# Two-layer MLP with GELU and a 4x4 patch filter: batches of three chunks on four PSUM slots, y transposed from PSUM, and the second bias added with x

**Profiler page.** How to read it: one execution, slowest core, us unless ns; L and a number is a source line. 1 busy time by engine, 2 the same in 40 slices (tenths; PEclk the granted TensorE clock), 3 DMA queues, 4 the chain that set the end, 5 groups by cost and what they waited for, 6 DMA issues and landing times.

```text
span 309.2 us, 5354 instructions; the slowest of 8 cores (308.0 to 309.2 us)
## 1 busy us (share of the span) xinstructions
PE 262.1 (85%) x2172; PEld 132.6 (43%) x2172; DVE 194.0 (63%) x254; ACT 180.2 (58%) x198; POOL 62.4 (20%) x68
## 2 busy tenths in 40 slices
PE   0200067999999999999999999999999999999993
PEld 0000066754444554444455444444444445454542
DVE  0687979875445566544656656666666666667545
ACT  1300000088887888888788866666666667776540
POOL 0100000163232223322223322112222222220000
PEclk9999999999999999999999999999999999999999
DMA  7999999900000000000000035888888788798917
GB/s 178 311 337 343 333 352 306 315 7 2 0 0 2 1 0 2 0 0 2 0 3 1 0 127 154 267 273 270 263 261 259 252 262 263 169 365 216 381 41 273
DMA packets 12552, 50.96 MB, mean 165 GB/s; under 512 B 1392, under 2 KB 1392, under 8 KB 10608
## 3 DMA queue, kind: packets, MB, share of 16 engines
q1 hardware_dynamic: 12384, 50.34, 49.8%
q10 hardware_dynamic: 144, 0.29, 0.4%
HBM read 33.84 MB, written 16.78 MB: 164 GB/s over the span
## 4 chain that ended last, share of the span: by engine, by line
PE 74%; DMA 20%; DVE 3%; issue 1%; SPq 0%; DVEq 0%; ACT 0%
PE yps L462 36%; DMA image<-x 17%; PE hps L441 13%; PE hps L446 9%; PE hps L451 9%; PE hps L481 4%; DMA sums<-xo 3%; PE hps L497 1%; DVE image L373 1%; DVE sums L364 1%; DVE stats L383 1%; PE hps L516 0%; SPq L207 0%; DVE image L357 0%; DVE xl L351 0%
## 5 line engine op out<-in xcount | busy, mean ns | idle before, releaser
L269 ACT ACTIVATE hid<-hps,small 128x1024 f32<-128x1024 f32 x128 | 132.3, 1117 | 53.9 <-PE hps L451 53.9
L462 PE MATMUL yps<-hid,small 128*64 128x512 f32 x512 | 120.0, 601 | 0.0
L357 DVE STREAM_TRANSPOSE image<-ysb 128x512 f32<-128x512 f32 x64 | 66.4, 1065 | 55.5 <-ACT ysb L278 55.3
L261 POOL TENSOR_SCALAR xh<-image,nmean 128x512 fp32r<-128x512 f32 x62 | 60.2, 973 | 155.6 <-PE hps L451 153.8
L278 ACT ACTIVATE ysb<-yps,small 128x512 f32<-128x512 f32 x64 | 44.0, 688 | 53.7 <-PE yps L462 53.1
L462 PEld LDWEIGHTS yps<-hid,small 128*64 128x64 f32 x512 | 32.6, 136 | 67.2 <-issue 50.7
L441 PE MATMUL hps<-xh,w1h 64*128 64x512 f32 x256 | 57.9, 440 | 0.2 <-DVE sums L364 0.2
L451 PE MATMUL hps<-xl,w1h 64*128 64x512 f32 x256 | 52.1, 390 | 0.0
L446 PE MATMUL hps<-xh,w1l 64*128 64x512 f32 x256 | 52.1, 390 | 0.0
L351 DVE SCALAR_TENSOR_TENSOR xl<-image,nmean,xh 128x512 fp32r<-128x512 f32 x64 | 50.8, 832 | 0.7 <-POOL xh L261 0.6
L364 DVE TENSOR_TENSOR sums<-hps,sums 128x1024 f32<-128x1024 f32 x24 | 28.4, 1220 | 32.5 <-PE hps L481 32.2
(11 more groups left out here) (34 smaller groups left out, 35.6 us busy)
## 6 DMA issues: line engine op xcount, KB each, us to landing
image<-x SPq DMA_DIRECT2D x15, 1024.0 KB, 12.3
sums<-xo SPq DMA_DIRECT2D x24, 512.0 KB, 6.0
out<-sums SPq DMA_DIRECT2D x24, 512.0 KB, 5.0
image<-xo SPq DMA_DIRECT2D x8, 512.0 KB, 9.2
out<-image SPq DMA_DIRECT2D x4, 512.0 KB, 6.6
out<-image SPq DMA_DIRECT2D x8, 256.0 KB, 2.8
image<-x SPq DMA_DIRECT2D x1, 512.0 KB, 12.1
image<-x SPq DMA_DIRECT2D x2, 256.0 KB, 8.6
```

Source lines behind the costliest of these rows:

```text
L261: nc.gpsimd.tensor_scalar(xh[:, c % SPLIT], image[:, c], nmean[:], 1.0, ALU.add, ALU.mult).then_inc(high_ready, 1)
L269: nc.scalar.activation(hid[:, u % KEPT], h_of(u), ACT.Gelu, bias=b1[:, u % SETS:u % SETS + 1]).then_inc(gelu_done, 1)
L357: V.transpose(turned(c), ysb[:, c % YS]).then_inc(transposed, 1)
L462: last = T.matmul(yps[i * C:(i + 1) * C, c % TWO], w2[:, m], hid[:, u % KEPT, i], start=m == 0, stop=m == SETS - 1)
```

**Old kernel.**

| | us |
|---|---|
| median of 3 runs | 312.75 (311.83 to 313.19) |
| the profiled execution, its own time | 311.02 |
| its span on the slowest core, by the trace | 309.2 |
| PE (TensorE) busy | 262.1 (85%) |
| DVE (VectorE) busy | 194.0 (63%) |
| ACT (ScalarE) busy | 180.2 (58%) |
| POOL (GpSimd) busy | 62.4 (20%) |

**Computes.**

```python
def _L0_conv_ref(x, w1, b1, w2, b2, cweight):
    P = 4
    h = jnp.einsum('bchw,oc->bohw', x, w1) + b1[None, :, None, None]
    h = jax.nn.gelu(h, approximate=False)
    y = jnp.einsum('bchw,oc->bohw', h, w2) + b2[None, :, None, None]
    b, c, H, W = y.shape
    y = y.reshape(b, c, H // P, P, W // P, P).transpose(0, 2, 4, 3, 5, 1)
    yf = jnp.fft.rfft2(y.astype(jnp.float32), axes=(3, 4), norm='ortho')
    w = cweight[..., 0] + 1j * cweight[..., 1]
    yf = yf * w
    y = jnp.fft.irfft2(yf, s=(P, P), axes=(3, 4), norm='ortho')
    y = y.transpose(0, 5, 1, 3, 2, 4).reshape(b, c, H, W)
    return y.astype(x.dtype)
# _gn: normalization over 32 groups of 2 channels
x = x + _L0_conv_ref(_gn(x), w1, b1, w2, b2, cweight)
```

**Change tried.** The 64 chunks are worked on in 20 batches of three and two batches of two. PSUM becomes four slots of two banks, in an order that rotates from batch to batch; y has no banks of its own and is written to a slot that a unit of the first layer of the same batch has left. VectorE transposes y straight from PSUM, and ScalarE's copy with b2 is gone; b2 times the filter's response at frequency 0 is added per partition when x is added. For that an addition of 1024 columns becomes four of 256, because the channel on a partition changes within the group. The convolution works on 16 chunks at a time from batch 6 on. The rings of `xh` and `xl` grow from four to six chunks, and the additions into the image's own place get semaphores of their own.

```diff
-BATCHES = (32, 16)
+BATCHES = (16, 16, 16)
...
-BURST_PAIRS = range(17, 29)
-SMALL_PAIRS = (29, 30)
-BEHIND = {24: 20, 25: 21, 26: 22, 27: 23, 28: 24, 29: 24, 30: 25, 31: 25}
+MID_BURSTS = {b: k for k, b in enumerate((6, 7, 8, 9, 11, 12, 13, 14, 16, 17, 18, 19))}
+MID_SMALLS = {20: IN_BURSTS, 21: IN_BURSTS + NI}
+BEHIND = {24 + n: 9 + 2 * n for n in range(8)}
...
-COUPLES = CHUNKS // TWO
+THREE = 3
+CHUNKS_OF = [THREE] * 20 + [TWO] * 2
+FIRST_OF = [sum(CHUNKS_OF[:b]) for b in range(len(CHUNKS_OF))]
 UNITS = CHUNKS * SETS
-BATCH = TWO * SETS
-LAG = 2
-SPLIT = 4
-YS = 4
-HS = 3
+SLOTS = 4
 KEPT = 6
+RING_X = 6
...
+def slot_orders():
+    orders = [(0, 1, 2, 3)]
+    for chunks in CHUNKS_OF:
+        o = orders[-1]
+        orders.append((o[1], o[3], o[0], o[2]) if chunks == THREE else (o[3], o[1], o[2], o[0]))
+    return orders
+ORDERS = slot_orders()
+BATCH_OF = [b for b, chunks in enumerate(CHUNKS_OF) for _ in range(chunks)]
...
+        bias = sb("bias", [P, BIASES])
+        scaled = hid[0:CH * FREQS, 0, 0].rearrange("p (l o) -> p l o", o=POS)
...
-        hps = ps("hps", [P, HS, NI, CW])
-        yps = ps("yps", [P, TWO, CW])
+        slots = ps("slots", [P, SLOTS, NI, CW])
...
-            return hps[:, u % HS]
-        def z_of(n, j):
-            return h_of(BATCH * j + 1 + n % NI)
+            b = BATCH_OF[u // SETS]
+            return slots[:, ORDERS[b][(u - SETS * FIRST_OF[b]) % SLOTS]]
+        def y_of(c):
+            b = BATCH_OF[c]
+            return slots[:, ORDERS[b][2 if CHUNKS_OF[b] == THREE else 0], (c - FIRST_OF[b]) % TWO]
+        def z_of(n, b):
+            return slots[:, ORDERS[b + 1][1 + n % NI]]
         def z_of_step(n, step):
             k = (STEPPED * (n - FIRST_LAST) + step) % STEP_BANKS
-            return (hps[:, 0], hps[:, 1], hps[:, 2], yps[:])[k][:, :, 0:CW // STEPPED]
+            return slots[:, ORDERS[-1][k], :, 0:CW // STEPPED]
...
+            nc.gpsimd.tensor_tensor(bias[:], b2, dc, ALU.mult).then_inc(bias_ready, 1)
...
-            pool.wait_ge(high_ready, TWO)
-            for c in range(TWO, CHUNKS):
-                if c >= SPLIT:
-                    pool.wait_ge(mm1_done, SETS * (c - SPLIT + 1))
-                nc.gpsimd.tensor_scalar(xh[:, c % SPLIT], image[:, c], nmean[:], 1.0,
+            pool.wait_ge(high_ready, THREE)
+            for c in range(THREE, CHUNKS):
+                if c >= RING_X:
+                    pool.wait_ge(mm1_done, SETS * (c - RING_X + 1))
+                nc.gpsimd.tensor_scalar(xh[:, c % RING_X], image[:, c], nmean[:], 1.0,
...
-            def copy_y(c):
-                act.wait_ge(mm2_done, c + 1)
-                if c >= YS:
-                    act.wait_ge(transposed, c - YS + 1)
-                nc.scalar.activation(ysb[:, c % YS], yps[:, c % TWO], ACT.Identity,
-                                     bias=b2[:, 0:1]).then_inc(ycopied, 1)
...
-            for j in range(COUPLES):
-                if j:
-                    copy_y(TWO * j - 2)
-                for u in range(BATCH * j, BATCH * (j + 1)):
-                    gelu(u)
-                if j:
-                    copy_y(TWO * j - 1)
-            for c in range(CHUNKS - TWO, CHUNKS):
-                copy_y(c)
+            for u in range(UNITS):
+                gelu(u)
...
             def transpose(c):
-                dve.wait_ge(ycopied, c + 1)
-                V.transpose(turned(c), ysb[:, c % YS]).then_inc(transposed, 1)
-            def add_x(n, j):
-                dve.wait_ge(z_ready, n // NI + 1 if n < IN_BURSTS else n + 1 - IN_BURSTS // NI)
+                dve.wait_ge(mm2_done, c + 1)
+                V.transpose(turned(c), y_of(c)).then_inc(transposed, 1)
+            def add_x_burst(n, b):
+                dve.wait_ge(z_ready, n // NI + 1)
                 dve.wait_ge(xo_in[n % SUMS], 16 * (n // SUMS + 1))
-                part = sum_of(n)
-                V.tensor_tensor(part, z_of(n, j), part, ALU.add).then_inc(z_added, 1)
+                _, _, cl, fours = BURSTS[n // NI]
+                for ch in range(CH):
+                    for m in range(fours):
+                        of = slice(m * CW // fours, (m + 1) * CW // fours)
+                        at = CH * cl // QUARTERS + fours * ch + m
+                        part = sum_of(n)[:, ch, of]
+                        last = V.scalar_tensor_tensor(part, z_of(n, b)[:, ch, of], bias[:, at:at + 1], part,
+                                                      ALU.add, ALU.add)
+                last.then_inc(z_added, 1)
+            def small_bias(cl, m):
+                at = CH * CL // QUARTERS + cl // HALVES + m
+                return bias[:, at:at + 1]
+            def add_x_small(n, b):
+                dve.wait_ge(z_ready, n + 1 - IN_BURSTS // NI)
+                dve.wait_ge(xo_late[n - IN_BURSTS], 16)
+                _, cl = SMALLS[n - IN_BURSTS]
+                for m in range(PART // HALVES):
+                    of = slice(m * N, (m + 1) * N)
+                    part = sum_of(n)[:, :, of]
+                    last = V.scalar_tensor_tensor(part, z_of(n, b)[:, :, of], small_bias(cl, m), part, ALU.add, ALU.add)
+                last.then_inc(z_added, 1)
...
-                    V.tensor_tensor(part, z_of_step(n, step), part, ALU.add).then_inc(z_added, 1)
+                    whole = sum_of(n)[:, step].rearrange("p (i w) -> p i w", i=NI)
+                    for m in range(PART // HALVES // STEPPED):
+                        of = slice(m * N, (m + 1) * N)
+                        part = whole[:, :, of]
+                        last = V.scalar_tensor_tensor(part, z_of_step(n, step)[:, :, of],
+                                                      small_bias(cl, step * (PART // HALVES // STEPPED) + m), part,
+                                                      ALU.add, ALU.add)
+                    last.then_inc(z_added, 1)
...
+            for c in range(1, THREE):
+                split_high(c)
+                split_low(c)
+            dve.wait_ge(bias_ready, 1)
+            for b, first in enumerate(FIRST_OF):
+                if b:
+                    transpose(first - 1)
+                if b + 1 < len(CHUNKS_OF):
+                    for c in range(FIRST_OF[b + 1], FIRST_OF[b + 1] + CHUNKS_OF[b + 1]):
                         split_low(c)
-                if j in BURST_PAIRS:
-                    for n in range(NI * BURST_PAIRS.index(j), NI * (BURST_PAIRS.index(j) + 1)):
-                        add_x(n, j)
-                if j in SMALL_PAIRS:
-                    for n in range(IN_BURSTS + NI * SMALL_PAIRS.index(j), IN_BURSTS + NI * (SMALL_PAIRS.index(j) + 1)):
-                        add_x(n, j)
-                if j:
-                    transpose(TWO * j - 1)
-            for c in range(CHUNKS - TWO, CHUNKS):
-                transpose(c)
+                transpose(first)
+                if b in MID_BURSTS:
+                    for i in range(NI):
+                        add_x_burst(NI * MID_BURSTS[b] + i, b)
+                if b in MID_SMALLS:
+                    for i in range(NI):
+                        add_x_small(MID_SMALLS[b] + i, b)
+                for c in range(first + 1, first + CHUNKS_OF[b] - 1):
+                    transpose(c)
+            transpose(CHUNKS - 1)
...
+            def free_slot(b, k):
+                first = FIRST_OF[b]
+                if k == 0:
+                    pe.wait_ge(gelu_done, SETS * first)
+                if k == THREE:
+                    pe.wait_ge(transposed, first)
+                if k in (1, 2) and b - 1 in MID_BURSTS:
+                    pe.wait_ge(z_added, NI * MID_BURSTS[b - 1] + k)
+                if k in (1, 2) and b - 1 in MID_SMALLS:
+                    pe.wait_ge(z_added, MID_SMALLS[b - 1] + k)
             def mm1(u):
                 c, m = divmod(u, SETS)
                 part = slice(m * P, (m + 1) * P)
+                b = BATCH_OF[c]
+                k = u - SETS * FIRST_OF[b]
                 pe.wait_ge(high_ready, c + 1)
-                if u >= HS:
-                    pe.wait_ge(gelu_done, u - HS + 1)
-                j, k = divmod(u, BATCH)
-                if k < NI:
-                    if j - 1 in BURST_PAIRS:
-                        pe.wait_ge(z_added, NI * BURST_PAIRS.index(j - 1) + k + 1)
-                    if j - 1 in SMALL_PAIRS:
-                        pe.wait_ge(z_added, IN_BURSTS + NI * SMALL_PAIRS.index(j - 1) + k + 1)
+                if k >= SLOTS:
+                    pe.wait_ge(gelu_done, u - SLOTS + 1)
+                elif b:
+                    free_slot(b, k)
...
             def mm2(u):
                 c, m = divmod(u, SETS)
+                first = FIRST_OF[BATCH_OF[c]]
                 pe.wait_ge(gelu_done, u + 1)
-                if m == 0 and c >= TWO:
-                    pe.wait_ge(ycopied, c - TWO + 1)
+                if u == SETS * first and CHUNKS_OF[BATCH_OF[c]] == THREE:
+                    pe.wait_ge(gelu_done, u + THREE)
+                if m == 0 and c == first + TWO:
```

(156 more changed lines are left out.)

**Estimate beforehand.** TensorE was taken to bound the kernel where the change acts: -7 us at its turns, +3 us of stalls behind convolutions, +1.9 us in the tail, -2.1 us on 312.75 us. Predicted 310.6 us, 8 times in 10 between 306.5 and 315.5 us.

**After the run.** The edit hardly moved the run time (+0.48%).

The changed kernel takes 313.66 us (median), the kernel before 312.34 us in the same rounds: a ratio of 1.0048, 95% interval 1.0033 to 1.0063, so 1.5 us slower. Two of the twelve executions of the changed kernel, 333.45 and 339.27 us, are not in this ratio, as cores of one die ran at a granted clock of 0.87 to 0.95 in them. The profiled execution took 313.62 us, with spans of 309.1 to 311.8 us on its cores.

The account below looks back on a forecast made before the run.

Parts of the forecast that it names:

- the case within 0.5%: Whole kernel: time within 0.5% of the kernel before, chance 0.21, against 0.50 for faster and 0.29 for slower.
- TensorE bounds the loop, ScalarE's copies free nothing by themselves: Main loop: TensorE busy 109.00 of 109.00 us, ScalarE 87.84 us; dropping 64 copies of y frees no time by itself.
- The gain where TensorE turns from one layer to the other: TensorE's layer switches: 32 x 0.39 = 12.5 us lost before, 22 x 0.25 = 5.5 us after, 7 us less.
- The stall behind each convolution: Fourth slot: VectorE needs 5.0 to 5.6 us, TensorE's work covers 5.1; 0 to 0.5 us in 12 batches, about 3 us.
- The tail: Kernel's end: additions before the last transpose 1.6 us more, stepped additions 1 us more, missing copy gives back 0.7 us.
- The way to the other side: Small additions of 0.45 us or more: 12 batches stall 0.7 us, tail grows 3 us, turn costs 0.35 us; 315.5 us.

**Why the prediction was wrong.**

Forecast was 310.6 us, 2.1 us faster than before. Measured was a ratio of 1.0048 (1.0033 to 1.0063), 1.5 us slower, which lies inside the range and on the other side; at 0.48% it falls in the case within 0.5%, which had a chance of 0.21. Two steps failed: the stall of TensorE behind each convolution was put at 3 us and took 7.3 us, and the longer convolution bursts, 2.9 us, were put at nothing. That the change is only 3.6 us off the forecast is luck, because the gain of the new batches was forecast 4.0 us too small and the stall 4.3 us too small.

The main cause of the outcome: the new batches do save 11 us on TensorE, and the additions of x in parts of 256 columns and the narrower convolution matmuls take it back. The parts stall TensorE in the loop for 7.3 us and in the last batch for 0.6 us, eight convolution bursts grow by 2.9 us together, and the tail grows by 1.7 us in the median of the eight cores of the profiles: -11.0 + 7.3 + 0.6 + 2.9 + 1.7 = +1.5 us. Each cost was taken away or put in by itself: with whole additions in the loop alone the kernel took 305.29 us against 313.66 us, with whole additions in the last batches and the tail alone 310.49 us, with both 303.38 us (b2's part is left out where additions are whole), and the kernel before, given the narrower bursts alone, took 314.74 us against 311.75 us in its rounds.

- **TensorE bounds the loop, ScalarE's copies free nothing by themselves: right by the traces; no run dropped the copies alone.** TensorE stays busy without a gap ahead of the convolutions, while ScalarE's busy time falls from 180.2 to 135.0 us over the span. In the kernel before, ScalarE had ended its copy and waited 0.20 us for TensorE when it began the GELUs of a pair:

```profile
155.51 4.13 ACT L269 ACTIVATE hid<-hps,small 128x1024 f32<-128x1024 f32 x4 [0.20 <-PE hps L451]
```

- **The gain where TensorE turns from one layer to the other, forecast as 7 us: right in kind, too small.** A chunk took 3.375 us before and 9.61 / 3 = 3.203 us in a batch of three; 64 x 0.172 = 11.0 us, and the kernel before with the narrower bursts against the changed kernel with whole additions gave 11.4 us. The first layer took 3.17 us for two chunks and takes 4.31 us for three: 64 x (1.584 - 1.435) = 9.5 us. At the step that the forecast used, 2.78 / 12 = 0.232 us, a batch of three loses 4.31 - 18 x 0.232 = 0.13 us at its turn, where 0.25 us was forecast. The second layer gives the rest, which the forecast did not have: a unit takes 5.30 / 6 = 0.883 us where it took 3.58 / 4 = 0.895 us, 1.5 us over 128 units.
- **The stall behind each convolution, forecast as 0.25 us in 12 batches, 3 us: a step that failed in size.** Behind a convolution VectorE makes eight small additions and two transposes before the slot of the fourth first-layer unit is free, and TensorE has three units (128 hidden channels of a chunk each) of each layer to do meanwhile. VectorE's side was inside its estimate of 5.0 to 5.6 us: the small additions start 0.394 us apart (3.23 us for eight, the last of them 0.475 us long), and from the end of the convolution to the start of the fourth unit it takes 5.28 us. The work that covers it on TensorE was the wrong term. It was put at 5.1 us and is 4.83 us (the convolution ends at 140.26 us, and TensorE is free behind the third unit at 145.09 us). So it waits 0.45 us, and the three units behind the wait take 2.30 us where they take 2.13 us in the kernel with whole additions, for which the forecast had no term: 0.61 us in all (a batch of 11.79 us against 11.18 us), 12 times. The wait of 0.6 us in the last batch, behind additions of the same kind, was not in the forecast either.
- **The convolution's bursts: left out of the forecast, put at nothing without a reason; the step that turns its side.** The diff turned eight bursts over 32 chunks into eight over 16 chunks, with the same columns in twice as many instructions; on TensorE a burst of 64 instructions of 256 columns takes 1.43 us where 32 of 512 columns took 1.07 us. With this term alone the forecast would have been -2.1 + 2.9 = +0.8 us.
- **The tail, forecast as 1.9 us more: near in sum.** It grew from 11.0 to 13.4 us on the profiled core and from 11.1 to 12.8 us in the median of the eight cores. On the profiled core the first stepped convolution starts 2.41 us behind the last second-layer matmul instead of 1.96 us, the stepped additions take 6.36 instead of 4.88 us (1.5 us more, where 1 us was forecast), and the last stores another 0.4 us.
- **The way to the other side, small additions of 0.45 us or more: its condition did not come, most of its consequences did.** The additions took 0.394 us. Even so all 12 batches stalled, for 0.61 us where this case had 0.7 us, and the tail grew by 2.4 us on the profiled core where it had 3 us; what it had wrong was a turn that still costs 0.35 us. Its time does not follow from its terms either: 12.5 - 22 x 0.35 = 4.8 us saved, 12 x 0.7 + 3 = 11.4 us back, so about 319 us and not 315.5 us.

The Trainium skill's page VectorE: DVE Perf Modes, section on the errata of trn2, gives 120 cycles plus the columns, at 0.96 GHz, for a VectorE instruction that reads PSUM; by that 256 columns take an estimated 392 ns, and the trace agrees with 394 ns from start to start. For 1024 columns the estimate would be 1192 ns; two whole additions and the transpose behind them in the loop start 1.14 us apart (138.26 to 140.54 us for two), and the measurement decides. The Trainium skill's page Perfetto Trace Analysis, section Optimizing Scalar/DVE Operations, says that grouping into larger operations can improve throughput when the engine is saturated. VectorE is busy for 66% of the span here, and larger additions gave 10 us; what counted was that it was the last to finish in the chain that frees a slot.

The parts of the loop add up to -11.0 + 7.3 + 0.6 + 2.9 = -0.2 us, and the loop went down by 0.4 us on the profiled core. What stays open: the profiled core's span grew by 2.6 us, more than the 1.5 us of the ratio. Part of it (0.58 us) lies ahead of the loop, where x is loaded, and part in the last stores; the cores of one profile differ by over 1 us among themselves ahead of the loop, and by up to 1.0 us in the last stores. Whether the instruction with the bias or the cut into four costs more, and how the 11 us divide between batches of three, the fourth slot and the missing copy, was not tried apart.

**What to carry to other kernels.**

When an engine with much idle time gets more instructions, its busy share does not say whether they are free: take the point where its input appears and the point where its result is needed, and set its whole chain (here 5.28 us) against what the bounding engine has to do in between (4.83 us), read from starts in the trace. Go through a diff for every constant that changes the shape of a matmul, since the same columns in twice as many instructions were 34% dearer on the bounding engine. And when a large rearrangement moves the time little, look for a gain and a cost of the same size: here taking the additions whole showed that they had taken back 10 of 11 us.

**What the runs showed of the hardware.**

- VectorE transposes 512 columns from PSUM in the same time as from SBUF: 64 transposes took 65.8 us after, from PSUM, and 66.4 us before, from SBUF.
- An addition with a scalar of 256 columns costs 0.394 us from start to start; one of 1024 columns without a scalar costs 1.14 us. Four small ones are 1.58 us, 0.44 us more for the same columns.
- Convolution matmuls on 32x32 parts of the array: 32 instructions of 512 columns took 1.07 us, 64 of 256 columns 1.43 us, both at a granted clock of 1.00.
- After the wait at the fourth unit, three units of the first layer took 2.30 us, without the wait 2.13 us; a wait of 0.45 us cost 0.61 us.
